# A recommendation tower: pair blocks cut elsewhere, copies and layer 2 issued in another order

### What does this kernel compute?

```python
e = jnp.stack([tbl_0[ids[:, 0]], ..., tbl_25[ids[:, 25]]], axis=1)
combined = jnp.concatenate([dense_features[:, None, :], sparse_features], axis=1)
interactions = jnp.einsum('bfd,bgd->bfg', combined, combined)
iu, ju = jnp.triu_indices(F, k=1)
z = jnp.concatenate([dense_features, interactions[:, iu, ju]], axis=1)
h = jnp.concatenate([z, r_dense_features], axis=1)
h = jnp.maximum(h @ W_top1 + b_top1, 0.0)   # 607 x 512
h = jnp.maximum(h @ W_top2 + b_top2, 0.0)   # 512 x 256
y = h @ W_top3                              # 256 x 1
```

### What was edited?

The second block of pairs ends at vector 8 instead of 9 and the third begins there: 22 partitions x 4 columns and 18 x 7 instead of 22 x 5 and 17 x 6. The products of a tile are called in two halves, with a turn between those of tile 0. The copy of tile 1's last group (group_copy 9) moves on ACT from behind the transfer and the late chunk of tile 0 to between the two copies of tile 0's products, and DVE's group_copy(8) likewise. Turns and layer 2 of tiles 0 and 1 change places, layer 2 of tile 2 moves from behind the last tile's products to ahead of its last turn but one, the second filling of PE has 4 transposes instead of 12, and in the tail ACT copies the late group ahead of its transfer.

```diff
--- before.py
+++ after.py
@@ -29,7 +29,7 @@
 RING = 24
 TABLES = 3
 WARM_UP = 45
-FILL = [24, 12]
+FILL = [24, 4]
 
 
 PICKED = [8, 17, 18, 20, 25, 6, 11, 13, 14]
@@ -76,8 +76,8 @@
 
 CHUNKS = 4
 ONES_ROW, ONES_CHUNK = 0, 1
-BLOCKS = [(1, 1, 4, 9), (2, 0, 9, 15), (3, 0, 15, 26)]
-CHUNK_ROWS = [Q * (NL - 1) + NV, 111, 102, 121]
+BLOCKS = [(1, 1, 4, 8), (2, 0, 8, 15), (3, 0, 15, 26)]
+CHUNK_ROWS = [Q * (NL - 1) + NV, 89, 126, 121]
 MOVES = len(BLOCKS)
 SP_BLOCKS, ACT_BLOCKS = BLOCKS[:2], BLOCKS[2:]
 
@@ -350,24 +350,23 @@
             def quad(t, k):
                 return vecT[:, t, k // PAIR, :, :, k % PAIR]
 
-            def products(t, first=0):
+            def products(t, n, first=0):
                 rows_of = ROWS - first
-                if t == 0:
+                if t == 0 and n == 0:
                     pe.wait_ge(kept, NP)
                     pe.wait_ge(pads_zero, 4)
                     pe.wait_ge(dense_spread, 1)
-                for n in range(GRAMS):
-                    if t > 0:
-
-                        pe.wait_ge(z_dve, GRAMS * (t - 1) + n + 1)
-                        pe.wait_ge(z_act, GRAMS * (t - 1) + n + 1)
-                    for k in range(BATCH_K):
-                        for s in range(0, QUADS, SIDE):
-                            few = quad(t, n * BATCH_K + k)[:, s:s + SIDE, :]
-                            last = nc.tensor.matmul(gram[n][s * Q:s * Q + rows_of, k, 0:SIDE * (COLS - first)],
-                                                    few.rearrange("p s v -> p (s v)")[:, first:ROWS],
-                                                    few[:, :, first:COLS], start=True, stop=True)
-                    last.then_inc(gram_done, 1)
+                if t > 0:
+
+                    pe.wait_ge(z_dve, GRAMS * (t - 1) + n + 1)
+                    pe.wait_ge(z_act, GRAMS * (t - 1) + n + 1)
+                for k in range(BATCH_K):
+                    for s in range(0, QUADS, SIDE):
+                        few = quad(t, n * BATCH_K + k)[:, s:s + SIDE, :]
+                        last = nc.tensor.matmul(gram[n][s * Q:s * Q + rows_of, k, 0:SIDE * (COLS - first)],
+                                                few.rearrange("p s v -> p (s v)")[:, first:ROWS],
+                                                few[:, :, first:COLS], start=True, stop=True)
+                last.then_inc(gram_done, 1)
 
             def late_products():
 
@@ -467,33 +466,37 @@
             turn(6)
             turn(7)
             copied(NG)
-            products(0)
+            products(0, 0)
             turn(8)
+            products(0, 1)
             turn(9)
             copied(2 * NG)
-            products(1)
+            products(1, 0)
+            products(1, 1)
             turn(2 * NG)
             layer1(0)
             turn(2 * NG + 1)
-            turn(2 * NG + 2)
             layer2(0)
             layer1(1)
+            turn(2 * NG + 2)
             turn(2 * NG + 3)
+            layer2(1)
             turn(2 * NG + 4)
-            layer2(1)
             copied(3 * NG)
-            products(2)
+            products(2, 0)
+            products(2, 1)
             turn(3 * NG)
             stay_warm(FILL[0])
             turn(3 * NG + 1)
             stay_warm(FILL[1])
             layer1(2)
             turn(3 * NG + 2)
+            layer2(2)
             turn(3 * NG + 3)
             copied(4 * NG - 1)
-            products(LAST, first=NL)
+            products(LAST, 0, first=NL)
+            products(LAST, 1, first=NL)
             turn(4 * NG - 1)
-            layer2(2)
             last_dense()
             copied(4 * NG)
             late_products()
@@ -589,22 +592,22 @@
             w1d_sum()
             group_copy(6)
             gram_copy(0, 0)
+            group_copy(8)
             gram_copy(0, 1)
-            group_copy(8)
             gram_copy(1, 0)
             gram_copy(1, 1)
             group_copy(2 * NG)
+            output(0)
             group_copy(2 * NG + 2)
-            output(0)
             group_copy(2 * NG + 4)
             output(1)
             gram_copy(2, 0)
             gram_copy(2, 1)
             group_copy(3 * NG + 1)
             group_copy(3 * NG + 3)
+            output(2)
             gram_copy(LAST, 0)
             gram_copy(LAST, 1)
-            output(2)
             dve.wait_ge(gram_done, TILES * GRAMS + 1)
             late_copy(nc.vector.tensor_copy, 0)
             late_copy(nc.vector.tensor_copy, 1).then_inc(late_dve, 1)
@@ -720,10 +723,10 @@
             keep(NP - 1)
             group_copy(7)
             gram_copy(0, 0)
+            group_copy(9)
             gram_copy(0, 1)
             move_blocks(act, 0, ACT_BLOCKS)
             late_chunk(0)
-            group_copy(9)
             gram_copy(1, 0)
             gram_copy(1, 1)
             move_blocks(act, 1, ACT_BLOCKS)
@@ -737,12 +740,12 @@
             move_blocks(act, 2, ACT_BLOCKS)
             late_chunk(2)
             group_copy(3 * NG)
+            hidden(2)
             group_copy(3 * NG + 2)
-            hidden(2)
             gram_copy(LAST, 0)
             gram_copy(LAST, 1)
+            group_copy(4 * NG - 1)
             move_blocks(act, LAST, ACT_BLOCKS)
-            group_copy(4 * NG - 1)
             act.wait_ge(gram_done, TILES * GRAMS + 1)
             late_copy(nc.scalar.copy, 2)
             late_copy(nc.scalar.copy, 3).then_inc(late_act, 1)
```

### Where does the old version spend its time?

How to read it: one execution, slowest core, us unless ns; L and a number is a source line. 1 busy time by engine, 2 the same in 40 slices (tenths; PEclk the granted TensorE clock), 3 DMA queues, 4 the chain that set the end, 5 groups by cost and what they waited for, 6 DMA issues and landing times.

```text
span 116.0 us, 2734 instructions
## 1 busy us (share of the span) xinstructions
PE 103.0 (89%) x1127; PEld 90.5 (78%) x1127; DVE 58.0 (50%) x121; ACT 59.8 (52%) x110; POOL 69.3 (60%) x75
## 2 busy tenths in 40 slices
PE   4999999989999999993399999999964998999990
PEld 4997778667875888792399989989954988999960
DVE  5576999988999798145025112054410002521321
ACT  6195999999999999333624430213530013422310
POOL 2777777777777777777776776776776600000000
PEclk9999999999999999999959999999997699999999
DMA  2799999997869992221422421121142100030000
GB/s 37 197 252 227 294 249 254 240 243 184 209 147 279 381 351 67 65 54 45 105 72 51 93 79 45 54 65 51 49 103 65 45 23 6 0 51 14 6 0 1
DMA packets 7685, 13.78 MB, mean 119 GB/s; under 512 B 2208, under 2 KB 4436, under 8 KB 7673
## 3 DMA queue, kind: packets, MB, share of 16 engines
q1 hardware_dynamic: 4969, 8.90, 28.8%
q0 software_dynamic: 2176, 4.46, 14.7%
q10 hardware_dynamic: 528, 0.25, 1.5%
HBM read 12.92 MB, written 0.00 MB: 111 GB/s over the span
## 4 chain that ended last, share of the span: by engine, by line
PE 55%; DMA 15%; ACT 9%; issue 9%; DVE 6%; SPq 4%; DVEq 0%; ACTq 0%
PE gram L367 11%; PE h1p L390 11%; DMA packed<-z 9%; DMA raw<-in_tbl 6%; PE gram L327 5%; PE spare L327 5%; DVE z L511 4%; PE gram L323 4%; PE spare L323 4%; PE turned L338 4%; ACT distance L646 4%; PE spare L418 3%; PE h1p L385 3%; ACT hi L629 3%; PE gram L390 2%
## 5 line engine op out<-in xcount | busy, mean ns | idle before, releaser
L306 POOL DMA_INDIRECT rows<-in_tbl,idx x68 | 68.5, 1008 | 22.0 <-issue 20.1
L529 DVE TENSOR_SCALAR marks<-idb,rowid 125x512 fp32r<-125x512 int16 x60 | 24.7, 481 | 1.1 <-DMA idb<-in_ids_by_field 1.1
L367 PE MATMUL gram<-vecT 128*59 128x52 f32 (+1 forms) x512 | 16.7, 232 | 4.6 <-issue 4.0
L367 PEld LDWEIGHTS gram<-vecT 128*59 128x59 f32 (+1 forms) x512 | 16.2, 145 | 5.6 <-issue 4.7
L505 DVE COPY vecT<-turned 128x384 f32<-128x384 f32 (+1 forms) x10 | 6.1, 607 | 22.7 <-PE turned L338 22.7
L511 DVE COPY z<-gram 27x416 f32<-27x416 f32 (+1 forms) x16 | 9.0, 566 | 14.4 <-PE gram L367 11.8
L511 ACT COPY z<-gram 27x416 f32<-27x416 f32 (+1 forms) x16 | 7.8, 485 | 14.4 <-PE gram L367 11.3
L390 PE MATMUL h1p<-packed,w1p 123*128 123x128 f32 (+3 forms) x104 | 15.1, 289 | 0.0
L390 PEld LDWEIGHTS h1p<-packed,w1p 123*128 123x128 f32 (+3 forms) x104 | 14.0, 207 | 0.0
L535 DVE TENSOR_TENSOR lo<-raw,gram 125x1024 fp32r<-125x1024 f32 x9 | 10.9, 1215 | 3.6 <-ACT gram L634 3.6
L323 PE MATMUL spare<-marks,hi 125*128 125x512 f32 x40 | 11.1, 408 | 0.3 <-ACT marks L650 0.3
(11 more groups left out here) (55 smaller groups left out, 108.7 us busy)
## 6 DMA issues: line engine op xcount, KB each, us to landing
raw<-in_tbl SPq DMA_DIRECT2D x9, 480.0 KB
rows<-in_tbl,idx POOLq DMA_INDIRECT x68, 4.4
w1p<-in_w_packed SPq DMA_DIRECT2D x2, 512.0 KB, 7.8
idb<-in_ids_by_field SPq DMA_DIRECT2D x2, 384.0 KB, 10.1
w1d<-in_w_dense SPq DMA_DIRECT2D x1, 512.0 KB, 5.5
w2s<-in_W_top SPq DMA_DIRECT2D x1, 512.0 KB
idb<-in_ids_by_field SPq DMA_DIRECT2D x1, 256.0 KB, 5.9
dense<-in_dense_t SPq DMA_DIRECT2D x1, 256.0 KB, 10.2
```

Of the source, the lines that this page charges most:

```text
L306: pool.indirect_dma_start(rows[:, place(t, v), :], None, tables[f][:, :], bass.IndirectOffsetOnAxis(ap=idx[:, t, f:f + 1], axis=0)).then_i ...
L367: last = nc.tensor.matmul(gram[n][s * Q:s * Q + rows_of, k, 0:SIDE * (COLS - first)], few.rearrange("p s v -> p (s v)")[:, first:ROWS], fe ...
L529: nc.vector.tensor_scalar(marks[:, m % 2, c, :], idb[0:SHARE, m, :], rowid[0:SHARE, row_at(m) + c:row_at(m) + c + 1], None, AluOpType.is_e ...
```

### How long did it take before?

| | |
|---|---|
| time, median of 3 (range) | 117.92 us (117.91 to 118.23) |
| the profiled execution's own time | 117.79 us |
| its span | 116.0 us |
| mean granted clock of TensorE | 0.97 |
| PE busy | 103.0 us (89%) |
| DVE, ACT busy | 58.0, 59.8 us |
| POOL | 69.3 us; 68 gathers of 0.94 us, 1.25 us from one to the next |
| last gather issued | about 92.1 us |
| layer 1 of tile 1 at full clock | 70.25 to 74.65 us |
| products of tile 2 | 77.46 to 81.2 us |
| granted clock, 86.0 to 88.5, 88.5 to 92.0, 92.0 to 94.8 us | 0.99, 0.52, 1.00 |

### Faster or slower?

Faster: a run takes 3.6% less time than it did.

The changed kernel takes 113.46 us (median of 4, 113.23 to 113.72) against 117.91 us (median of 4, 116.95 to 118.23): ratio 0.9636, 95% interval 0.9576 to 0.9696, 4.45 us less. The profiled execution took 113.72 us with a span of 111.9 us, against 117.79 and 116.0 us.

A forecast was written before the change was run, and what follows sets the result against it. The prediction took PE to be held by copies behind ACT's transfer, the packed pairs' landing and the GpSimd gathers. Its terms, -2.0 - 1.9 - 1.5 + 2.3 - 1.7, summed to -4.8 us: 113.1 us, range 111.0 to 115.6.

The forecast's parts named there:

- a block of 17 partitions uses one engine: Packed pairs on SP's queue: 224 packets fit one engine for 17 partitions; 20 to 23 GB/s for 2.2 us looks like one.
- the landing moves 1.9 us forward: Packed pairs: blocks of 22 and 18 partitions use 11 and 9 engines, so each landing comes about 1.9 us earlier.
- layer 1 of tile 2 regains its clock: Layer 1 of tile 2: most of the 2.48 us wait ahead goes, and with it the half-clock start; 1.5 us in the sum.
- The upper bound of 1.8 us: Layer 1 of tile 2: the most that losing its half-clock start was said to be worth.
- the earlier copy starts the products of tile 1 near 54 us: First tile pair: with ACT's copy ahead, tile 1's products begin near 54 for 57.07; tile 2's near 75.4 for 77.4, -2.0 us.
- the rest being held by the gathers: Ahead of tile 2's products: gathers issued 1.25 us apart, tile 2's last landing near 73.5, keep the early gain from carrying on whole.
- layer 2 of tile 2 ahead of the last products: Tail: layer 2 adds 1.97 us plus about 0.3 of wait before the last products; the stretch behind them gives 1.7 back.
- The share given to ACT's earlier copy: Last products to late products: ACT's earlier copy also shortens this stretch, within -3.0 us of 6.75, of which 1.7 was counted.
- The sum: Whole kernel: -2.0 - 1.9 - 1.5 + 2.3 - 1.7 = -4.8 us, near 113.1 us.
- Three terms: Tile 2's products -2.0 us, pairs' landing -1.9 us, and layer 2 of tile 2 moved, +2.3 and -1.7 us.
- The way to slower: Tail: transfers land no earlier, gathers eat the early gain, layer 2 delays the last landing 2.2 us, to 120.1; slower 0.07.

### Why was the prediction right, and where its steps missed?

The main cause of the gain is the new cut of the pair blocks. Put alone into the kernel before, it gave 113.84 us; in the traces it is 3.70 of the 3.96 us that the whole change gains between the first products and the output. 1.9 us of these are the earlier landing of tile 2's pairs, and 1.6 us are the full clock that layer 1 of tile 2 keeps because PE no longer idles for 2.48 us ahead of it. With all the rest of the change and the old cut the kernel took 122.25 us. The block of 17 partitions had gone through one DMA engine; the new blocks, of 22 and 18 partitions, go through 11 and 9.

- *That a block of 17 partitions uses one engine, and that the landing moves 1.9 us forward.* Right in kind: SP's queue went from 224 to 234 packets a tile, and the old block sent as 16 and 1 partitions showed 245 and landed 1.1 us earlier. From the last z copy to the landing of tile 2 it took 5.95 us before and 4.44 us in the changed kernel, 1.5 us less and not 1.9; with the new cut alone it took 4.0 us, 1.9 less. The four traces with the new cut show 4.04 to 4.44 us, so that the size was right within what these traces scatter.
- *That layer 1 of tile 2 regains its clock, 1.5 us.* Right. It took 6.3 us, 3.5 of them at a granted clock near 0.52, before and 4.7 us at full clock after. A longer filler in the kernel before (30 transposes for 12), with the landing as late as ever, gave the same 1.6 us. The upper bound of 1.8 us was too high: at full clock layer 1 takes 4.6 to 4.7 us, and not 4.5.
- *That the earlier copy starts the products of tile 1 near 54 us and brings tile 2's forward by 2.0 us, the rest being held by the gathers.* The start was right (54.47), the 2.0 us too large: 1.39 us, or 1.7 counted from the first products. With the order of tiles 0 and 1 put back into the changed kernel it became 1.31 us longer. The gain also hangs on the new cut, which this step did not say: in the changed kernel with the old cut the products of tile 1 start as early, but those of tile 2 gain only 0.41 us, as PE then waits 2.23 us for the pairs of tile 0. Named wrongly was what eats the rest: PE did not wait for a gather at the late group's turn (74.62 us, no idle time ahead of it). It waited for ACT's ReLU ahead of both layers 2 (0.45 and 0.18 us of idle time) and for DVE's copy of the late group (0.78 us), which the old order had hidden behind turns and behind layer 2. From the start of layer 1 of tile 0 to the products of tile 2 it takes 15.9 us now for 14.6.
- *That layer 2 of tile 2 ahead of the last products costs 2.3 us there and gives 1.7 back.* The terms were 2.46 (layer 1's end to the last products, 3.77 us for 1.31) and 1.46 (the last products to the late ones, 5.29 for 6.75). Net 1.0 us lost for 0.6 forecast. With layer 2 put back behind the products the stretch from layer 1 of tile 2 to the late products was 0.9 us shorter. So this part of the change is a loss in the traces, carried by the rest. The share given to ACT's earlier copy shows only together with layer 2's move: with layer 2 left in that stretch and the copy early it took 6.85 us, no less than the 6.75 before.
- *The sum*, 4.8 us, stands against 4.45 us by the medians and 4.1 us by the spans of the two profiled executions. By stretches from the first products: -1.69 to the products of tile 2, -1.50 to layer 1, -1.60 in layer 1, +2.46, -1.46, and -0.17 behind the late products, together -3.96; then +0.30 at the start and -0.44 behind the output's issue. Three terms were too favourable by 0.3, 0.4 and 0.4 us; the clock's was 0.1 us too small, and the last three parts, which no term held, give 0.3 us together. So the closeness of 113.1 to 113.46 us is in part luck: the misses were on the favourable side, and what no term held made up some of them. The size of the gain also depends on the kernel before: its executions with the highest mean clock (0.985) took 115.7 to 117.0 us, and against their median of 116.32 us the gain would be an estimated 2.9 us.
- *The way to slower*, landings no earlier and the last one pushed back by layer 2 to 120.1 us, was real as a mechanism: with the old cut it came to 122.25 us. It did not happen because the cut took the landing off the end of the tail: the transfers stop near 102.2 us, ahead of the late products' end at 103.1.

### What carries over to other kernels?

Look at a transfer's number of partitions before its bytes: 17 went over one DMA engine and 18 over nine, and moving the cut by one column was worth more than all the reordering. The packets beyond the rows, in the queue's count, told the number of engines in all three cuts here. Test the parts of a bundled change one by one: one part here (layer 2 ahead of the last products) cost 0.9 us in the traces, and without the new cut the rest cost 4 us. An instruction moved to fill a wait may leave bare the wait that it had been covering.

### What did the runs show of the hardware?

- Clock: after 3.8, 2.48 and 4.45 us without matmuls the granted clock was at half (1.2 of 2.4 GHz) in a part of the next stretch, in these traces; after 1.76, 1.65, 1.33, 0.84 and 0.55 us ahead of the same layer 1, and after 2.23 us ahead of layer 1 of tile 0, it was not. It does not fall alike each time: the unchanged kernel took 115.7 to 121.0 us, in step with a mean granted clock of 0.985 to 0.94, and the changed one 113.23 to 113.72 us with a clock of 1.0 in all four runs. A part of the gain is that the changed kernel leaves PE idle for 1.76 us at most behind the first products, where the kernel before had 3.78 and 2.48 us.
- A transfer of 102 rows of 512 bytes on one engine ran at 20 to 23 GB/s for its last 2.2 us, while in the 2 us before, with two transfers on 11 engines each under way as well, 41 to 166 GB/s were moved.
- With the old cut in the changed kernel the transfers of tile 2's pairs landed 7.05 us after the last z copy, in the kernel before 5.95 us, and in the kernel before with the longer filler 6.28 us. No run told why.
